# Graph sums on one core: chunk areas of PSUM cleared by ScalarE, destination sums as bf16 products

## The chip, the cores and the metric

The kernel runs on one core of a Trainium2 chip. The metric is device time in microseconds (us) of the core, from launch to end. The engines are named as in the profile: PE (TensorE matmul), PEld (TensorE weight load), DVE (VectorE), ACT (ScalarE), POOL (GpSimd) and SP (SyncE, which issues DMAs).

## The reference, cut to what matters

x has 1250 rows of 1024. There are 40000 edges, each with a source, a destination and a weight. The layer is a residual sum of a graph convolution and a linear attention, and after it a mixture of experts. The change touches the sums over edges of the graph convolution:

```
w_out = segment_sum(edge_w, src); w_in = segment_sum(edge_w, dst)
c = edge_w * rsqrt(w_out[src] * w_in[dst])
deg_out = max(segment_sum(1, src), 1); deg_in = max(segment_sum(1, dst), 1)
xs = x * rsqrt(deg_out); msg = xs[src] * c
agg = segment_sum(msg, dst) * rsqrt(deg_in)
gnn = relu(agg @ W + b)
```

The kernel gets it from an adjacency matrix: entry (dst, src) is the sum of the weights of the edges between the two. Beside it stand four sums: weights and edges by source, weights and edges by destination.

## The kernel before, in words

The 1250 nodes make 10 tiles of 125 (TT), and so 100 blocks of (destination tile, source tile). `build` writes one program per engine by hand; semaphores order them. Each engine works its own list in order.

**Places and scatter.** DVE splits each edge's source and destination into tile and place in the tile (lines 769 to 780) and writes a record of four 4-byte fields into `rec`: source place, destination place, and the weight as two parts whose sum is the weight. From 48.5 us to 546.0 us POOL scatters the records into the DRAM table `rec_d` (line 682), sorted by block, in chunks of 128 edges; unused places hold -1. There are 416 chunks (NCH). Meanwhile PE, DVE and ACT do the attention part.

**Chunk stage.** From 589 us to 886 us PE does two things in turn. The product of the normalised x with the graph weight W runs as 20 row tiles (n = 0 to 19), each of 8 steps ("slots") of three products (`three`, lines 1220 to 1222; the operands are split in two parts hi and lo). From tile 2 on, `between(s)` puts groups of four chunks (CG = 4, 104 groups) behind the three products: `groups_at` spreads 104 groups over the 144 slots, so that 40 slots have none. For a group k:

- DVE (`one_hots`, line 979) makes two one-hot tiles from the record: `ohd` (128 edges x destination place, with a column of ones at the end) and `ohs` (by source). It works two groups ahead, into one of two buffers.
- ACT (`weighted`, line 537, two chunks) and POOL (line 692, two chunks) multiply `ohd` by the weight into `mvt`.
- PE (`chunk_group`, line 1350) clears the group's two PSUM banks with two products of zeros (line 1356, one row of `lower` as weights), adds four products of `ohd` with the record (line 1361: sums by destination, 4 columns), and four of `ohs` with `mvt` (line 1369: the adjacency columns and the sums by source; each is carried out in two passes). The columns that each lands in come from a register. The banks are 4 and 5 for even k, 6 and 7 for odd k.
- DVE adds the two banks to the adjacency matrix `adj` (line 997) and raises `adj_sum`; the clearing of group k waits for the addition of group k - 2.

Within one group DVE's order is: wait for PE's group k, make both one-hots of group k + 2, add the banks of group k. ACT also copies each finished row tile to `ty` (line 554), and in tile n = 9 it and DVE split the next weight slots (lines 484 and 816).

**After the stage** DVE reduces the sums to norms (lines 1003 to 1012), ACT takes roots, and the row tiles come back from DRAM as `yraw`, scaled by the norms (line 572).

Of the kernel before, what the change touches and what calls it, by code (L numbers as in the profile page):

```python
# [5 lines left out]
F32 = mybir.dt.float32  # L6
# [84 lines left out]
def build(nc, x, edges_c, w_c, wmain, bqkv, bg, wr_t, wpre, wgate, wpost, out, debug=None):  # L91
    with ExitStack() as ctx:
# [88 lines left out]
        rec = at(take(EC * 16), [TT, EC, 4], FR, "rec")  # L181
# [17 lines left out]
        rl = at(CST, [128, NCH, 4], FR, "rl")  # L199
        ohd = at(CST + 6656, [128, 2, CG, TT + 1], FR, "ohd")  # L200
        ohs = at(CST + 10688, [128, 2, CG, TT], F32, "ohs")
        mvt = at(CST + 14688, [128, 2, CG, 128], F32, "mvt")
        wt = at(CST + 18784, [128, NCH], F32, "wt")
# [50 lines left out]
        minus = at(EBO + 512, [128, NCH], FR, "minus")  # L254
# [5 lines left out]
        rec_d = dram("rec_d", [128 * NCH, 4], FR)  # L260
# [52 lines left out]
        wt_ok = sem("wt_ok")  # L313
# [161 lines left out]
        def _(act):  # L475
# [162 lines left out]
        def _(pool):  # L638
            steps = Count(pool, pool_step)
            nc.gpsimd.memset(minus[:, :].bitcast(F32), -1.0).then_inc(const_ok, 1)  # L640
# [47 lines left out]
            pool.dma_start(rl[:, :, :], rec_d.rearrange("(p k) f -> p k f", p=128)).then_inc(rl_in, 16)  # L688
            pool.wait_ge(wt_ok, 1)
            for k in range(NGR):  # L690
                pool.wait_ge(ohd_ok, k + 1)
                nc.gpsimd.tensor_tensor(mvt[:, k % 2, 2:CG, 0:TT + 1], ohd[:, k % 2, 2:CG, :].bitcast(F32),  # L692
                                        wt[:, k * CG + 2:(k + 1) * CG, None].broadcast_to([128, CG - 2, TT + 1]),
# [64 lines left out]
        def _(dve):  # L758
# [124 lines left out]
            dve.wait_ge(offs_in, 32)  # L883
            v.memset(vt[:, :, :, 128:129], 1.0).then_inc(at_evac, 1)
# [84 lines left out]
            v.memset(ohd[:, :, :, TT:TT + 1].bitcast(F32), 1.0)  # L969
# [4 lines left out]
            v.tensor_tensor(wt[:, :], rl[:, :, 2].bitcast(F32), rl[:, :, 3].bitcast(F32), ALU.add).then_inc(wt_ok, 1)  # L974

            def one_hots(k):

                for a, oh, done in ((1, ohd, ohd_ok), (0, ohs, ohs_ok)):
                    v.tensor_tensor(oh[:, k % 2, :, 0:TT], iota[:, None, :].broadcast_to([128, CG, TT]),  # L979
                                    rl[:, k * CG:(k + 1) * CG, a:a + 1].bitcast(F32).broadcast_to([128, CG, TT]),  # L980
# [566 lines left out]
```

## Time and profile before

| what | value |
|---|---|
| runs | 1686.37 us median of 3 (1683.57 to 1688.08) |
| profiled execution, own time | 1688.36 us |
| its span | 1686.2 us (2.2 us lie around it) |
| PE busy | 1459.1 us, 87% |
| PEld busy | 1218.8 us, 72% |
| DVE busy | 938.0 us, 56% |
| ACT busy | 383.9 us, 23% |
| POOL busy | 670.1 us, 40% |
| granted TensorE clock, mean | 0.933 of 2.4 GHz |

A busy PE is not a PE at its peak: the profile's ends of matmuls are modelled, and products overlap in it. The distance from the start of one product to the start of the next is therefore read from the timeline, not from the mean duration of one. In the rows below a duration stands beside the start, "x4" joins four instructions that follow one another, and the bracket gives idle time of the engine just before and what ended it.

### The profile page before, as it was taken

Reading aid. Unit: us, or ns where it says so; the run is one execution under the profiler, and the core shown is the slowest. Engines: PE = TensorE matmul, PEld = TensorE weight load, DVE = VectorE, ACT = ScalarE, POOL = GpSimd, SP = SyncE. Lnnn points to the kernel's source line nnn. Section 1 sums busy time; section 2 is a strip of 40 time slices with the busy share of each in tenths; the row PEclk is TensorE's granted clock in tenths of the full one; section 3 lists DMA queues with packets and bytes.
Section 4 is the critical chain, followed back from the end, with each engine's and each line's share of the span. In section 5 each row is a group of like instructions: output and inputs, shape, how many; then the busy total and the mean of one; then the engine's idle time right before and its main releaser. Section 6 shows DMA issues by size and latency. Waiting matters only on the chain.

```text
span 1686.2 us, 22781 instructions
## 1 busy us (share of the span) xinstructions
PE 1459.1 (87%) x7788; PEld 1218.8 (72%) x7788; DVE 938.0 (56%) x1866; ACT 383.9 (23%) x769; POOL 670.1 (40%) x579
## 2 busy tenths in 40 slices
PE   2489989879988699999996999770999999999996
PEld 2367878767878577777774787640978988988984
DVE  7956556556453566776666554484164265356341
ACT  2112011212021122332223000112143243334220
POOL 1688778888787033333331111025021230231210
PEclk9999999989999799999998999755899999999998
DMA  4343233333233300000007343306265575584541
GB/s 143 63 65 52 3 52 34 45 53 52 3 52 33 113 13 14 20 19 14 19 13 189 122 126 117 123 1 202 65 214 142 152 232 146 148 245 138 160 126 33
DMA packets 194285, 149.96 MB, mean 89 GB/s; under 512 B 143290, under 2 KB 154178, under 8 KB 194209
## 3 DMA queue, kind: packets, MB, share of 16 engines
q1 hardware_dynamic: 45400, 108.64, 20.7%
q0 software_dynamic: 146800, 38.82, 14.6%
q10 hardware_dynamic: 2009, 1.51, 0.3%
q8 instruction: 46, 0.75, 0.2%
q14 instruction: 30, 0.25, 0.1%
HBM read 116.24 MB, written 34.91 MB: 90 GB/s over the span
## 4 chain that ended last, share of the span: by engine, by line
PE 76%; DVE 12%; DMA 5%; issue 4%; ACT 1%; POOL 1%; ACTq 0%; SPq 0%; POOLq 0%; DVEq 0%; PEldq 0%
PE P L1220 19%; PE P L1221 19%; PE P L1222 19%; PE P L1369 6%; PE P L1361 3%; PE P L1356 2%; PE P L1463 1%; PE P L1422 1%; DMA bq<-bqkv 1%; DMA yraw<-y_d 1%; PE P L1285 1%; DVE s_lo L816 1%; DVE hits L1140 1%; PE P L1299 1%; DMA attn_d<-sa 1%
## 5 line engine op out<-in xcount | busy, mean ns | idle before, releaser
L682 POOL DMA_INDIRECT rec_d<-rec,place_e x320 | 401.4, 1254 | 138.5 <-issue 138.5
L1220 PE MATMUL P<-s_hi,xt_hi 128*125 128x512 f32 x480 | 205.5, 428 | 3.9 <-DVE s_lo L816 3.9
L1221 PE MATMUL P<-s_lo,xt_hi 128*125 128x512 f32 x480 | 193.4, 403 | 0.0
L692 POOL TENSOR_TENSOR mvt<-ohd,wt 128x252 f32<-128x252 f32 x104 | 101.3, 974 | 230.4 <-DVE ohd L979 230.4
L1222 PE MATMUL P<-s_hi,xt_lo 128*125 128x512 f32 x480 | 192.8, 402 | 0.0
L1220 PE MATMUL P<-ex_hi,s_hi 128*128 128x392 f32 x512 | 176.6, 345 | 5.1 <-PE P L1222 5.1
L1221 PE MATMUL P<-ex_lo,s_hi 128*128 128x392 f32 x512 | 175.2, 342 | 0.0
L1222 PE MATMUL P<-ex_hi,s_lo 128*128 128x392 f32 x512 | 174.5, 341 | 0.0
L750 POOL DMA_INDIRECT out<-arow,places_tok x32 | 41.3, 1290 | 334.8 <-DVE arow L1191 308.4
L1180 DVE TENSOR_TENSOR gf<-sg,P 128x392 f32<-128x392 f32 x32 | 18.0, 563 | 205.8 <-ACT sg L622 205.8
L604 ACT CAST s_hi<-raw 128x512 fp32r<-128x512 f32 x192 | 107.3, 621 | 78.5 <-DMA raw<-wgate 47.3
L1175 DVE TENSOR_TENSOR s_lo<-raw,s_hi 128x512 fp32r<-128x512 f32 x192 | 121.9, 688 | 3.9 <-ACT s_hi L604 3.7
L979 DVE TENSOR_TENSOR ohd<-iota,rl 128x500 fp32r<-128x500 f32 x104 | 71.0, 683 | 91.9 <-PE P L1369 91.6
L537 ACT ACTIVATE mvt<-ohd,wt 128x126 f32<-128x126 f32 x208 | 71.9, 393 | 201.5 <-DVE ohd L979 201.5
L1369 PE MATMUL P<-mvt,ohs 128*125 128x128 f32 x832 | 117.2, 284 | 0.0
L1222 PEld LDWEIGHTS P<-s_hi,xt_lo 128*125 128x125 f32 x480 | 91.7, 191 | 23.5
L1220 PEld LDWEIGHTS P<-s_hi,xt_hi 128*125 128x125 f32 x480 | 92.5, 193 | 21.3 <-DVE xt_lo L838 4.2
L1221 PEld LDWEIGHTS P<-s_lo,xt_hi 128*125 128x125 f32 x480 | 92.3, 192 | 17.0
L1220 PE MATMUL P<-s_hi,g_hi 128*98 128x512 f32 x256 | 103.7, 405 | 0.3 <-PE P L1222 0.3
L1220 PEld LDWEIGHTS P<-ex_hi,s_hi 128*128 128x128 f32 x512 | 96.7, 189 | 8.3 <-issue 8.3
L1221 PE MATMUL P<-s_lo,g_hi 128*98 128x512 f32 x256 | 100.6, 393 | 0.0
L1222 PE MATMUL P<-s_hi,g_lo 128*98 128x512 f32 x256 | 100.4, 392 | 0.0
(242 smaller groups left out, 2826.2 us busy)
## 6 DMA issues: line engine op xcount, KB each, us to landing
raw<-wmain SPq DMA_DIRECT2D x32, 512.0 KB, 5.7
raw<-wpre SPq DMA_DIRECT2D x32, 512.0 KB, 5.4
raw<-wgate SPq DMA_DIRECT2D x32, 512.0 KB, 4.3
raw<-wpost SPq DMA_DIRECT2D x32, 512.0 KB, 4.7
rec_d<-rec,place_e POOLq DMA_INDIRECT x320, 2.6
attn_d<-sa SPq DMA_DIRECT2D x8, 625.0 KB
xin<-x SPq DMA_DIRECT2D x10, 448.0 KB
y_d<-ty SPq DMA_DIRECT2D x20, 224.0 KB
```

Source lines behind the costliest of these rows:

```text
L537: act.activation(mvt[:, k % 2, c, 0:TT + 1], ohd[:, k % 2, c, :].bitcast(F32), ACT.Copy, scale=wt[:, k * CG + c:k * CG + c + 1]).then_inc( ...
L604: act.copy(dst[:, s, :], raw[:, s, :]).then_inc(hi_ok, 1)
L682: pool.indirect_dma_start(out=rec_d, out_offset=bass.IndirectOffsetOnAxis(ap=place_e[:, k:k + 1], axis=0), in_=rec[:, k, :], in_offset=Non ...
L692: nc.gpsimd.tensor_tensor(mvt[:, k % 2, 2:CG, 0:TT + 1], ohd[:, k % 2, 2:CG, :].bitcast(F32), wt[:, k * CG + 2:(k + 1) * CG, None].broadca ...
L750: pool.indirect_dma_start(out=out, out_offset=place(e, a, 1), in_=arow[a][:, :], in_offset=None, bounds_check=T - 1, oob_is_err=False).the ...
L979: v.tensor_tensor(oh[:, k % 2, :, 0:TT], iota[:, None, :].broadcast_to([128, CG, TT]), rl[:, k * CG:(k + 1) * CG, a:a + 1].bitcast(F32).br ...
L1175: v.tensor_tensor(lo[:, q, :], raw[:, q, :], hi[:, q, :].bitcast(F32), ALU.subtract).then_inc(lo_ok, 1)
L1220: mm(out, lh, rh, start=first, stop=False)
L1221: mm(out, lh, rl_, start=False, stop=False)
L1222: return mm(out, ll, rh, start=False, stop=last)
L1361: mm(flat[0:TT, low + TT + 3:][:, bass.ds(spot[c], 4)], ohd[:, p, c, 0:TT], rl[:, k * CG + c, :], start=False, stop=True, skip_group_check ...
L1369: ins = mm(flat[0:TT, low:][:, bass.ds(spot[c], 128)], ohs[:, p, c, :], mvt[:, p, c, :], start=False, stop=True, skip_group_check=True)
```

## The change

- The record is written as eight bf16 values in the same 16 bytes: the weight in fp32 (two values), the weight in three bf16 parts, destination place, source place, zero. POOL makes the weight parts before its scatters (six operations, behind a wait for the edges); DVE writes the places and no longer the weight parts. The sum of the two weight parts (`wt`) is gone: ACT and POOL read the fp32 weight from the record.
- `ohd` is bf16 and 128 wide; its last two columns are zeros. The four products by destination have bf16 operands of 128 weights and 4 columns: three weight parts and the place. They write 128 partitions of PSUM.
- From group 2 on PE no longer clears the banks: ACT copies a tile of zeros (`blank_w`) into both banks after DVE has added them, and PE waits for that (`zero_ok`) in place of `adj_sum`.
- DVE makes `ohd` of group k + 2, then adds the banks of group k, then makes `ohs` of group k + 2.
- The norms are reduced from the new columns: one reduction over three columns in place of two and an addition.

```diff
-        rec = at(take(EC * 16), [TT, EC, 4], FR, "rec")
+        rec_b = at(take(EC * 16), [TT, EC, 8], BF16, "rec_b")
...
-        ohd = at(CST + 6656, [128, 2, CG, TT + 1], FR, "ohd")
+        ohd = at(CST + 6656, [128, 2, CG, 128], BF16, "ohd")
...
+            def cleared(k):
+
+                act.wait_ge(adj_sum, k + 3)
+                act.copy(P[:, 4 + 2 * (k % 2):6 + 2 * (k % 2), 0:2 * BW],
+                         blank_w[:, None, :].broadcast_to([128, 2, 2 * BW])).then_inc(zero_ok, 1)
...
                         if k == 0:
-                            act.wait_ge(wt_ok, 1)
                             weighted(0)
                         if k + 1 < NGR:
                             weighted(k + 1)
+                        if 1 <= k < NGR - 1:
+                            cleared(k - 1)
...
+            pool.wait_ge(edges_in, 64)
+            nc.gpsimd.tensor_copy(rec_b[:, :, 0:2].bitcast(F32), wc[:, :, None])
+            nc.gpsimd.memset(rec_b[:, :, 7:8], 0.0)
+            steps.then(nc.gpsimd.tensor_copy(rec_b[:, :, 2], wc[:, :]))
+            steps.then(nc.gpsimd.tensor_tensor(wc[:, :], wc[:, :], rec_b[:, :, 2], ALU.subtract))
+            steps.then(nc.gpsimd.tensor_copy(rec_b[:, :, 3], wc[:, :]))
+            nc.gpsimd.tensor_tensor(rec_b[:, :, 4], wc[:, :], rec_b[:, :, 3], ALU.subtract).then_inc(rec_w, 1)
+            pool.wait_ge(rec_w, 1)
...
-            steps.then(v.tensor_copy(rec[:, :, 2], wc[:, :]))
-            v.tensor_tensor(rec[:, :, 3], wc[:, :], rec[:, :, 2].bitcast(F32), ALU.subtract)
-            v.tensor_scalar(rec[:, :, 0:2], rec[:, :, 0:2].bitcast(F32), 1.0, None, ALU.add)
...
+            v.tensor_scalar(rec_b[:, :, 5:7], rec_b[:, :, 5:7], 1.0, None, ALU.add)
...
-            v.memset(ohd[:, :, :, TT:TT + 1].bitcast(F32), 1.0)
+            v.memset(ohd[:, :, :, TT:TT + 1], 1.0)
+            v.memset(ohd[:, :, :, TT + 1:], 0.0)
+            v.memset(blank_w[:, :], 0.0)
...
-            v.tensor_tensor(wt[:, :], rl[:, :, 2].bitcast(F32), rl[:, :, 3].bitcast(F32), ALU.add).then_inc(wt_ok, 1)
...
                         if k + 2 < NGR:
-                            one_hots(k + 2)
+                            one_hot(k + 2, 5, ohd, ohd_ok)
                         blocks = adj[:, bass.ds(first[k % RB], CG * BW)].rearrange("p (b c) -> p b c", b=2)
                         dve.wait_ge(adj_sum, k + 2)
                         v.tensor_tensor(blocks, blocks, P[0:TT, 4 + 2 * (k % 2):6 + 2 * (k % 2), 0:2 * BW], ALU.add).then_inc(adj_sum, 1)
+                        if k + 2 < NGR:
+                            one_hot(k + 2, 6, ohs, ohs_ok)
...
-            v.tensor_reduce(nrm[:, 2, :], a4[:, :, :, TT + 5], X, ALU.add)
-            steps.then(v.tensor_reduce(nsc[:, 0, :], a4[:, :, :, TT + 6], X, ALU.add))
-            steps.then(v.tensor_reduce(nrm[:, 3, :], a4[:, :, :, TT + 4], X, ALU.add))
-            v.tensor_tensor(nrm[:, 2, :], nrm[:, 2, :], nsc[:, 0, :], ALU.add)
+            v.tensor_reduce(nrm[:, 2, :], a4[:, :, :, TT + 3:TT + 6], mybir.AxisListType.XY, ALU.add)
+            steps.then(v.tensor_reduce(nrm[:, 3, :], a4[:, :, :, TT + 6], X, ALU.add))
...
-                pe.wait_ge(adj_sum, k + 1)
-                for b in range(2):
-                    mm(P[0:TT, 4 + 2 * p + b, 0:2 * BW], lower[0:1, 0:TT].bitcast(BF16)[:, 0:TT],
-                       ones[0:1, 0:BW // 2].bitcast(BF16)[:, None, :].broadcast_to([1, 2, BW]),
-                       start=True, stop=True)
+                if k < 2:
+                    pe.wait_ge(adj_sum, 2)
+                    for b in range(2):
+                        mm(P[:, 4 + 2 * p + b, 0:2 * BW], lower[0:1, 0:TT].bitcast(BF16)[:, 0:128],
+                           ones[0:1, 0:BW // 2].bitcast(BF16)[:, None, :].broadcast_to([1, 2, BW]),
+                           start=True, stop=True)
+                else:
+                    pe.wait_ge(zero_ok, k - 1)
                 pe.wait_ge(ohd_ok, k + 1)
                 for c in range(CG):
-                    mm(flat[0:TT, low + TT + 3:][:, bass.ds(spot[c], 4)], ohd[:, p, c, 0:TT], rl[:, k * CG + c, :],
+                    mm(flat[:, low + TT + 3:][:, bass.ds(spot[c], 4)], ohd[:, p, c, :], rl_b[:, k * CG + c, 2:6],
                        start=False, stop=True, skip_group_check=True)
```

On PE, where a group begins behind the three products of a slot, before (ISA is the setting of the column register):

```order
L1222 MATMUL P<-s_hi,xt_lo 125x512
L1356 MATMUL P<-ones,lower 125x264 [waits adj_sum]
L1356 MATMUL P<-ones,lower 125x264
L1361 ISA [waits ohd_ok]
L1361 MATMUL P<-rl,ohd 125x4
```

and now (lines of the changed kernel; L1238 is the third product of a slot, L1380 the product by destination):

```order
L1238 MATMUL P<-s_hi,xt_lo 125x512
L1380 ISA [waits ohd_ok,zero_ok]
L1380 MATMUL P<-rl_b,ohd 128x4
L1380 ISA
L1380 MATMUL P<-rl_b,ohd 128x4
```

The two clearing products are gone, and the first product by destination follows the third product of the slot at once, behind two waits.

On DVE, one group of the steady part of the stage, before (`ohd` and `ohs` are the one-hots, `adj` the adjacency matrix):

```order
L979 TENSOR_TENSOR ohd<-iota,rl 128x4x125 [waits ch_mm]
L979 TENSOR_TENSOR ohs<-iota,rl 128x500
L997 ISA [waits adj_sum]
L997 TENSOR_TENSOR adj<-adj,P 125x528
L979 TENSOR_TENSOR ohd<-iota,rl 128x4x125 [waits ch_mm]
```

and now:

```order
L994 TENSOR_TENSOR ohd<-iota,rl_b 128x4x125 [waits ch_mm]
L1013 ISA [waits adj_sum]
L1013 TENSOR_TENSOR adj<-adj,P 125x528
L994 TENSOR_TENSOR ohs<-iota,rl_b 128x500
L994 TENSOR_TENSOR ohd<-iota,rl_b 128x4x125 [waits ch_mm]
```

The addition moved ahead of `ohs`. On ACT, in the same part, now (before, the rows of `mvt` follow one another with nothing between):

```order
L538 ACTIVATE mvt<-ohd,rl_b 128x126 [waits ohd_ok]
L538 ACTIVATE mvt<-ohd,rl_b 128x126
L544 CAST P<-blank_w 128x2x264 [waits adj_sum]
L538 ACTIVATE mvt<-ohd,rl_b 128x126 [waits ohd_ok]
L538 ACTIVATE mvt<-ohd,rl_b 128x126
```

The clearing of the banks stands behind the weighting of the next group on ACT's list.

## Rows read from the trace of the kernel before

**Rows 1.** The page: the chain that ended last, share of the span by engine.
```profile
PE 76%; DVE 12%; DMA 5%; issue 4%; ACT 1%; POOL 1%; ACTq 0%; SPq 0%; POOLq 0%; DVEq 0%; PEldq 0%
```

**Rows 2.** Chunk stage: length, busy us (count) PE, PEld, DVE, ACT, POOL, clock, DMA.
```profile
589.00:886.00 297.00, 295.89 (x1885) 228.69 (x1885) 201.76 (x326) 84.54 (x233) 101.30 (x104) 0.99 0.05 16
```

**Rows 3.** Timeline of PE, some slots: start us, us, instruction.
```profile
705.37 0.43 PE L1356 MATMUL P<-ones,lower 1*125 1x264 bf16 x2
...
707.60 0.40 PE L1222 MATMUL P<-s_hi,xt_lo 128*125 128x512 f32 x1
707.93 0.43 PE L1356 MATMUL P<-ones,lower 1*125 1x264 bf16 x2
...
710.17 0.39 PE L1222 MATMUL P<-s_hi,xt_lo 128*125 128x512 f32 x1
710.40 0.39 PE L1220 MATMUL P<-s_hi,xt_hi 128*125 128x512 f32 x1
```

**Rows 4.** Timeline of the weight loads at one of these groups.
```profile
707.38 0.18 PEld L1222 LDWEIGHTS P<-s_hi,xt_lo 128*125 128x125 f32 x1
707.93 0.19 PEld L1356 LDWEIGHTS P<-ones,lower 1*125 1x125 bf16 x2 [0.37 <-issue]
708.29 0.51 PEld L1361 LDWEIGHTS P<-rl,ohd 128*125 128x125 f32 x4 [0.18 <-issue]
708.73 0.95 PEld L1369 LDWEIGHTS P<-mvt,ohs 128*125 128x125 f32 x8
```

**Rows 5.** By source line: weight loads and register settings, ns min/median/max.
```profile
L1361 PEldq FUSED_REGOPS  x416: 46/46/46, 590.7 to 882.1; - x139
L1361 PEld LDWEIGHTS P<-rl,ohd x416: 183/188/333, 590.8 to 884.3; 128*125 128x125 f32 x139
L1356 PEld LDWEIGHTS P<-ones,lower x208: 127/132/226, 589.2 to 883.7; 1*125 1x125 bf16 x104
L1245 PEld LDWEIGHTS P<-bkt_oh,tri x320: 132/139/231, 38.7 to 494.0; 125*125 125x125 bf16 x160
```

**Rows 6.** Timeline of weight loads: ten 2-byte loads that follow one another.
```profile
403.86 1.14 PEld L1245 LDWEIGHTS P<-bkt_oh,tri 125*125 125x125 bf16 x10 [3.63 <-DVE bkt_oh L788]
```

**Rows 7.** Timelines of DVE and ACT at the group that ends at 707.3.
```profile
707.35 0.68 DVE L979 TENSOR_TENSOR ohd<-iota,rl 128x500 fp32r<-128x500 f32 x1 [0.67 <-PE P L1369]
707.95 0.67 DVE L979 TENSOR_TENSOR ohs<-iota,rl 128x500 f32<-128x500 f32 x1
708.53 0.70 DVE L997 TENSOR_TENSOR adj<-adj,P 125x528 f32 x1
...
708.06 0.69 ACT L537 ACTIVATE mvt<-ohd,wt 128x126 f32<-128x126 f32 x2 [1.39 <-DVE ohd L979]
```

**Rows 8.** By source line, ns min/median/max: copies on ACT, splits on DVE.
```profile
L554 ACT COPY ty<-P x20: 561/586/592, 572.6 to 886.3; 125x512 f32<-125x512 f32 x20
L816 DVE TENSOR_TENSOR s_lo<-raw,s_hi x64: 676/689/741, 88.2 to 725.9; 128x512 fp32r<-128x512 f32 x64
```

**Rows 9.** Timeline of DVE at the start of the chunk stage.
```profile
589.18 0.89 DVE L974 TENSOR_TENSOR wt<-rl 128x416 f32<-128x416 f32 x1
590.00 0.67 DVE L979 TENSOR_TENSOR ohd<-iota,rl 128x500 fp32r<-128x500 f32 x1
591.17 1.08 DVE L979 TENSOR_TENSOR ohd<-iota,rl 128x500 fp32r<-128x500 f32 x1
```

**Rows 10.** Timeline of DVE near the start of the program.
```profile
15.99 3.50 DVE L776 TENSOR_TENSOR oh_d<-iota,tc 125x3200 bf16<-125x3200 f32 x1
19.39 0.46 DVE L778 CAST rec<-wc 125x320 fp32r<-125x320 f32 x1
20.54 0.49 DVE L780 TENSOR_SCALAR rec<-rec 125x640 fp32r<-125x640 f32 x1
20.94 0.20 DVE L781 CAST iotab<-iota 125x100 bf16<-125x100 f32 x1
```

**Rows 11.** Timeline of ACT behind the chunk stage: the first scaling of a row tile.
```profile
897.29 1.15 ACT L572 ACTIVATE y_hi<-yraw,nsc 125x1024 fp32r<-125x1024 f32 x1 [7.55 <-DMA yraw<-y_d]
```

More of the change, by code:

```diff
@@ L197, in build @@
         e_b = at(take(4096), [128, 2, SC], F32, "e_b")
-        rl = at(CST, [128, NCH, 4], FR, "rl")
-        ohd = at(CST + 6656, [128, 2, CG, TT + 1], FR, "ohd")
-        ohs = at(CST + 10688, [128, 2, CG, TT], F32, "ohs")
-        mvt = at(CST + 14688, [128, 2, CG, 128], F32, "mvt")
-        wt = at(CST + 18784, [128, NCH], F32, "wt")
+        rl_b = at(CST, [128, NCH, 8], BF16, "rl_b")
+        ohd = at(CST + 6656, [128, 2, CG, 128], BF16, "ohd")
+        ohs = at(CST + 8704, [128, 2, CG, TT], F32, "ohs")
+        mvt = at(CST + 12704, [128, 2, CG, 128], F32, "mvt")
+        blank_w = at(CST + 16800, [128, 2 * BW], BF16, "blank_w")
         ty = at(CST + 22816, [TT, SC], F32, "ty")
@@ L312, in build @@
         ohs_ok = sem("ohs_ok")
-        wt_ok = sem("wt_ok")
+        zero_ok = sem("zero_ok")
+        rec_w = sem("rec_w")
         mva_ok = sem("mva_ok")
@@ L536, in weighted @@
                 for c in range(CG // 2):
-                    act.activation(mvt[:, k % 2, c, 0:TT + 1], ohd[:, k % 2, c, :].bitcast(F32), ACT.Copy,
-                                   scale=wt[:, k * CG + c:k * CG + c + 1]).then_inc(mva_ok, 1)
+                    act.activation(mvt[:, k % 2, c, 0:TT + 1], ohd[:, k % 2, c, 0:TT + 1], ACT.Copy,
+                                   scale=rl_b[:, k * CG + c, 0:2].bitcast(F32)).then_inc(mva_ok, 1)
+            def cleared(k):
+                act.wait_ge(adj_sum, k + 3)
+                act.copy(P[:, 4 + 2 * (k % 2):6 + 2 * (k % 2), 0:2 * BW],
+                         blank_w[:, None, :].broadcast_to([128, 2, 2 * BW])).then_inc(zero_ok, 1)
             act.wait_ge(phiq_ok, 24)
@@ L687, in _ @@
                 pool.wait_ge(scat[c], 16 * BC * NBLK // 2)
-            pool.dma_start(rl[:, :, :], rec_d.rearrange("(p k) f -> p k f", p=128)).then_inc(rl_in, 16)
-            pool.wait_ge(wt_ok, 1)
+            pool.dma_start(rl_b[:, :, :].bitcast(F32), rec_d.rearrange("(p k) f -> p k f", p=128)).then_inc(rl_in, 16)
             for k in range(NGR):
                 pool.wait_ge(ohd_ok, k + 1)
-                nc.gpsimd.tensor_tensor(mvt[:, k % 2, 2:CG, 0:TT + 1], ohd[:, k % 2, 2:CG, :].bitcast(F32),
-                                        wt[:, k * CG + 2:(k + 1) * CG, None].broadcast_to([128, CG - 2, TT + 1]),
+                nc.gpsimd.tensor_tensor(mvt[:, k % 2, 2:CG, 0:TT + 1], ohd[:, k % 2, 2:CG, 0:TT + 1],
+                                        rl_b[:, k * CG + 2:(k + 1) * CG, 0:2].bitcast(F32).broadcast_to([128, CG - 2, TT + 1]),
                                         ALU.mult).then_inc(mvp_ok, 1)
@@ L883, in _ @@
             dve.wait_ge(offs_in, 32)
+            dve.wait_ge(rec_w, 1)
             v.memset(vt[:, :, :, 128:129], 1.0).then_inc(at_evac, 1)
@@ L973, in _, with one_hot @@
             dve.wait_ge(rl_in, 16)
-            v.tensor_tensor(wt[:, :], rl[:, :, 2].bitcast(F32), rl[:, :, 3].bitcast(F32), ALU.add).then_inc(wt_ok, 1)
[L976 to L980, printed above, removed]
-                                    ALU.is_equal).then_inc(done, 1)
+            def one_hot(k, a, oh, done):
+                v.tensor_tensor(oh[:, k % 2, :, 0:TT], iota[:, None, :].broadcast_to([128, CG, TT]),
+                                rl_b[:, k * CG:(k + 1) * CG, a:a + 1].broadcast_to([128, CG, TT]),
+                                ALU.is_equal).then_inc(done, 1)
             window = [dve.alloc_register(f"window{k}") for k in range(RB)]
             for k in range(2):
-                one_hots(k)
+                one_hot(k, 5, ohd, ohd_ok)
+                one_hot(k, 6, ohs, ohs_ok)
             for n in range(2 * NT):
```

12 lines of the change are left out of this document (6 added, 6 removed).

## The prediction

> **What bounds the kernel now.** I read the chain of waits first. PE carries 76% of it [rows 1], so time is won where PE has less to do, or where what it waits for comes sooner. Then the busy times by stretch for the chunk stage, the only long stage that the change touches: PE is busy 295.89 of 297.00 us, at 0.99 of the full clock (2.4 GHz), DVE 201.76, POOL 101.30, ACT 84.54 [rows 2]. PE sets this stage, and the other engines have room. Then the timeline of PE inside it. Two slots that both hold a group begin 2.56 us apart (705.37 to 707.93); a slot's own products follow one another 0.23 apart (710.17 to 710.40), so a slot without a group takes 3 x 0.23 = 0.69 [rows 3]. 104 groups and 40 empty slots give 104 x 2.56 + 40 x 0.69 = 294 us, which is the stage; so this timeline stands for all of it. A group itself costs 2.56 - 0.69 = 1.87.
>
> What are these 1.87 us? The timeline of the weight loads shows two holes that the page's busy share hides. A load normally starts while the product before it runs: L1222's at 707.38, when L1222 itself starts at 707.60. The load of the first clearing product starts only at 707.93, after 0.37 of idle, and that of the first product by destination at 708.29, after another 0.18 [rows 3, 4]. The loader goes empty on both sides of the clearing products (one row of weights between full ones). The eight loads of L1369 that follow, which stand behind waits and register settings too, have none.
>
> **The clearing products (-58 us).** Without them the first product by destination is an ordinary follower of L1222: it starts 0.23 after it, at 707.60 + 0.23 = 707.83, its weights already there, and the second load starts then. Now the first load starts at 708.29 and the second one load later; four loads take 0.51 with the last lasting 0.19 (median 188 ns), so they are (0.51 - 0.19) / 3 = 0.107 apart, and the second starts at 708.40 [rows 3 to 5]. That is 0.57 saved per group, and 102 groups lose these products: 102 x 0.57 = 58.1. The lower end: the first load behind L1222 stays late as it is today, since it still stands behind semaphores. Then it starts at 707.93 in place of 708.29, 0.36 per group or 36.7 in all [rows 4]. I take the upper value, because waits and register settings alone make no hole at L1369 [rows 4].
>
> **The products by destination in bf16 (-20 us).** 416 products of 4 columns cost what their loads cost. The load is now of 2-byte values, 128 weights wide, and no row shows one. The trace has a 2-byte load at either end. Ten loads of L1245 (125 weights, all partitions) take 1.14 with the last lasting 0.132, so 0.112 apart [rows 5, 6]: against 0.107 that would be 2 us lost. The two of L1356 (125 weights, one partition) take 0.19 with 0.13 for the last, 0.06 apart [rows 4, 5]: 416 x (0.107 - 0.06) = 19.6 won. The floor is the register setting before each product, 46 ns [rows 5]: 25.4 won. I take 0.06. That is a choice: L1245 is nearer in partitions, but width is what the new load has and both rows lack, so neither measures it, and I keep 0.112 as a rival.
>
> On this the Trainium skill, "TensorE: Matmul & The Clock Gate", section "Weight-path perf modes", has a rule: loads of exactly 128 weights that are not fp32 are read faster, about twice as fast as measured there. By it a load would take an estimated 0.107 / 2 = 0.054 and the sum would be 2.5 us lower; by the row of L1245 it would be 22 higher. No run here shows such a load.
>
> **What the clearing costs on ACT (nothing on the path).** ACT writes 528 values per partition to two banks. No row shows ACT writing PSUM; the nearest, a copy of 512 from PSUM, takes 0.586 [rows 8], and I take 0.6. Per group ACT then has 0.69 of weighting [rows 7] and 0.6, which is 1.3 against a new average of 2.07 per group (below). What covers its latency: group k has ended when DVE starts at 707.35; `ohd` is ready at 708.03, the addition, now next, at 707.95 + 0.70 = 708.65, ACT's weighting at 708.75, the clearing at 709.35 [rows 7], 2.00 after the group's end. PE asks for it two groups on: 0.69 + 1.11 + 0.69 = 2.49 after that end (1.11 is the new cost of a group, 1.87 - 0.57 - 0.19). About 0.5 is left. If that cover were gone by d, each group would be d later.
>
> **DVE (+3 us).** Its three operations per group are unchanged in kind: a compare from f32 to bf16 costs 3.50 per 3200 [rows 10], 1.1 ns each like `ohd`'s 0.68 per 500 now. They take 708.53 + 0.70 - 707.35 = 1.88 [rows 7]. PE's slot with a group becomes 2.56 - 0.57 - 4 x 0.047 = 1.80, and with its share of empty slots (40 x 0.69 / 104 = 0.27) 2.07 on average. DVE lags by 0.08 in runs of groups and catches up in the empty slots. In tile 9 it also splits a weight slot, 0.689 [rows 8], which is 2.57 per slot: about 6 groups, each 0.5 late, +3. POOL's weighting, 101.30 / 104 = 0.97 [rows 2], keeps 1.1 us of room.
>
> **The edges of the stage (-0.6) and the start of the program (0).** `wt` goes: 590.00 - 589.18 = 0.82 on the path to the first one-hot [rows 9]; the two new memsets are small (0.2 taken). Near the start DVE begins each operation as the last one ends; there it loses 20.94 - 19.39 = 1.55 and gets back one pass of 0.40 (20.54 to 20.94): -1.15 [rows 10]. Against that POOL now works beside it, six operations. The price is in the one compare that POOL's weighting collided with: 1.08 in place of 0.67, so 0.41 each [rows 9], at most 6 x 0.41 = 2.5. I take the middle, about nothing, and keep -1.2 to +1.3. Here a rule speaks against the change: the Trainium skill, "SBUF — State Buffer", section "Who interferes with whom", says that DVE and GpSimd share a port pair, and that an operation of DVE with two SBUF inputs has to wait for a reading one of GpSimd. The trace agrees with it at that 1.08; by it alone the start would be up to 1.3 slower. The scatters behind the six wait for places that DVE makes later in any case. The norms lose an operation or two, but ACT's first scaling waits 7.55 us for a DMA [rows 11], so nothing comes of it.
>
> **Sum.** -58.1 - 19.6 + 3 - 0.6 = -75.3. The profiled execution took 1688.36 by its own time, which gives 1613; it stands 2.0 above the median of the runs, so the forecast is **1611 us** against 1686.37.
>
> **The rivals.**
> - *The 2-byte loads are no faster* (0.112, L1245's row): +21.7, less 2 because DVE no longer lags: **1631**. For it: 125 weights are nearly 128. Chance 0.22.
> - *The hole stays.* The first load behind the two waits cannot be pulled ahead of L1222's end, as at L1356 today: +21.4, **1632**, or 1652 with slow loads. Against it: L1369. Chance 0.14. This is the way in which the change would not do all that it says: products gone, their hole kept.
> - *The clearing is late.* PE reaches group k + 2 before ACT has cleared. From a group's end to the cleared bank is 2.00 by the rows above, and PE gives it 2.49; if signals and the row tile copy (0.586, 18 of them) cost 0.69 more in each group, 0.2 is lost per group, 20 in all: **1631**. Chance 0.08.
> - *Slower: ACT becomes the bound.* If a write of ACT to two banks costs far more than a read, ACT's list sets the stage: 0.69 + X per group and 0.1 for the row tiles. That passes today's 294 / 104 = 2.83 at X = 2.04. At X = 2.5 the stage takes 342, and the kernel is at **1734**. Against it: 2.04 is 3.5 times the nearest row. Chance 0.03.
>
> **How the numbers follow.** The forecast has 0.50, the rivals 0.22, 0.14, 0.08 and 0.03; 0.03 is for what I don't see. The lower end of the range is the floor of the loads (-5.8), no lag in tile 9 (-3) and the full gain at the start (-1.2): 1601, taken as 1600. The upper end takes in the three cases at 1631 and 1632 and nearly reaches both together: 1648. About 0.3% (5 us) is what a measurement of this kernel tells from no change. Every case but the slower one and half of the unseen lies below that: faster 0.95, within it 0.02, slower 0.03.
>
> **What would show it.** Right: slots with a group 1.8 apart in PE's timeline; no idle of the loader before the first product by destination; four of its loads within 0.3 in place of 0.51; the chunk stage near 220 us; ACT's clearing about 0.6; PE waiting for `zero_ok` hardly at all. Wrong: PE idle released by ACT's copy of `blank_w` (the clearing is late, or ACT the bound), loads still 0.11 apart (first rival), a hole of 0.3 before the first of them (second rival), or a granted clock well under 0.99 in this stage.

## The result, and the profile after

| kernel | median, us | runs | ratio to before, 95% interval |
|---|---|---|---|
| before | 1687.22 | 4, 1683.57 to 1689.31 | |
| changed | 1626.50 | 4, 1622.07 to 1627.51 | 0.9637 [0.9612, 0.9663] |

The change saves 60.7 us, where 75.3 were forecast; the time lies in the range given, 15.5 us above the value. The profiled execution took 1625.6 us, its span is 1623.9.

The page's chain of the changed kernel, by engine:

```profile
PE 74%; DVE 14%; DMA 5%; issue 4%; ACT 1%; POOL 1%; ACTq 0%; SPq 0%; POOLq 0%; DVEq 0%; PEldq 0%
```

PE still sets the end [rows 1]. The chunk stage by stretch, columns as in [rows 2]:

```profile
589.00:825.00 236.00, 229.91 (x1681) 182.20 (x1679) 199.67 (x320) 138.05 (x335) 64.06 (x104) 0.99 0.07 20
```

It is 61 us shorter than in [rows 2], the whole gain. The clock is the same. ACT has 54 us more to do. But PE is no longer busy throughout: 229.91 of 236.00 us in place of 295.89 of 297.00, so something now holds PE for six of them at least. Two stretches of PE's timeline show where (L1236 to L1238 are the three products of a slot, L1380 the product by destination, L1388 the adjacency product):

```profile
746.40 0.39 PE L1238 MATMUL P<-s_hi,xt_lo 128*125 128x512 f32 x1
746.63 0.25 PE L1380 MATMUL P<-rl_b,ohd 128*128 128x4 bf16 x4
746.74 1.12 PE L1388 MATMUL P<-mvt,ohs 128*125 128x128 f32 x8
...
748.16 0.40 PE L1238 MATMUL P<-s_hi,xt_lo 128*125 128x512 f32 x1
748.40 0.51 PE L1380 MATMUL P<-rl_b,ohd 128*128 128x4 bf16 x4
748.97 1.13 PE L1388 MATMUL P<-mvt,ohs 128*125 128x128 f32 x8
...
804.53 0.40 PE L1238 MATMUL P<-s_hi,xt_lo 128*125 128x512 f32 x1
804.77 0.25 PE L1380 MATMUL P<-rl_b,ohd 128*128 128x4 bf16 x4
804.88 1.12 PE L1388 MATMUL P<-mvt,ohs 128*125 128x128 f32 x8
...
806.30 0.40 PE L1238 MATMUL P<-s_hi,xt_lo 128*125 128x512 f32 x1
806.76 0.57 PE L1380 MATMUL P<-rl_b,ohd 128*128 128x4 bf16 x4
807.38 0.81 PE L1388 MATMUL P<-mvt,ohs 128*125 128x128 f32 x5
```

The groups at 746.63 and 804.77 are as forecast or better: the first product by destination 0.23 or 0.24 behind L1238, the first adjacency product 0.11 behind that, the next slot 1.77 later (748.40). The group at 748.40 takes 0.57 from its first product by destination to the adjacency, and the one at 806.76 comes 0.46 behind L1238 and takes 0.62. The timeline of the weight loads at an undisturbed group and at these two:

```profile
746.62 0.17 PEld L1380 LDWEIGHTS P<-rl_b,ohd 128*128 128x128 bf16 x4 [0.27 <-issue]
...
748.40 0.43 PEld L1380 LDWEIGHTS P<-rl_b,ohd 128*128 128x128 bf16 x4 [0.27 <-issue]
...
806.75 0.49 PEld L1380 LDWEIGHTS P<-rl_b,ohd 128*128 128x128 bf16 x4 [0.50 <-issue]
```

Undisturbed, four loads take 0.17 with the last lasting 0.096 (median), so they are 0.025 apart; at 748.40 and 806.75 they are 0.11 and 0.13 apart. All that the profile gives as the reason is "issue". The instructions of PE's sequencer, which sets registers and stands at waits ahead of the engine, are to be found under the source lines (PEldq; ns min/median/max, first and last start):

```profile
L1380 PEldq FUSED_REGOPS  x416: 46/46/46, 589.3 to 822.5; - x139
L1380 PEld LDWEIGHTS P<-rl_b,ohd x416: 95/96/105, 589.4 to 823.1; 128*128 128x128 bf16 x139
...
L1394 PEldq TENSOR_LOAD <-poff x26: 1102/1106/1683, 573.8 to 814.3; - x26
...
L1395 PEldq FUSED_REGOPS  x52: 125/155/183, 575.2 to 816.1; - x52
```

L1380's settings, one for each of a group's four products, show how far ahead it is. Its source line in three windows, for the groups at 746.63, 748.40 and 806.76:

```profile
L1380 PEldq FUSED_REGOPS  x4: 46/46/46, 745.5 to 745.9; - x4
...
L1380 PEldq FUSED_REGOPS  x4: 46/46/46, 748.1 to 748.6; - x4
...
L1380 PEldq FUSED_REGOPS  x4: 46/46/46, 806.7 to 807.0; - x4
```

At the undisturbed group all four begin 0.7 us or more ahead of the first product. At the two slow groups the first begins 0.3 and 0.1 ahead of it, and the others come one by one, 0.12 to 0.28 apart, between the products.

What held the sequencer at 806.76? At every fourth group (`spots_of`) it reads 16 column registers from SBUF: 1.1 us, then two settings. Between 804.5 and 807 the source lines place one such load at 805.0 and its settings from 806.1: just ahead of the slow group. The kernel before had the same load at the same places:

```profile
L1375 PEldq TENSOR_LOAD <-poff x26: 1101/1103/1294, 574.5 to 873.0; - x26
```

There it cost nothing, as the numbers under the next table show. The spacing of all groups gives the account. Over the 102 groups that ACT clears, I add up what lies over 0.235 (start of L1238 to start of L1380) and over 0.115 (L1380 to L1388):

| groups of the changed kernel | number | L1238 to L1380 | L1380 to L1388 | lost in all, us |
|---|---|---|---|---|
| undisturbed | 57 | 0.236 | 0.114 | 0.0 |
| with a register load | 25 | 0.442 | 0.545 | 15.9 |
| others, clear ended under 0.8 ahead of the product | 20 | 0.239 | 0.350 | 4.8 |

Before, a group took 0.69 (707.60 to 708.29 [rows 3, 4]) and 0.457 (mean of the groups), with a register load or without. So 102 x (0.69 + 0.457 - 0.35) = 81.3 us were to be had, 20.7 were lost, and 60.6 are left: the gain (60.7 by the medians; the stage alone, as measured below, gets 59.7 shorter).

The 15.9 us are of two kinds. Four of the 25 loads (k = 36, 48, 88, 100) took 1.56 to 1.68 us in place of 1.10, and their groups lost 5.6 us; the other 21 lost 10.3, 0.49 each. Why those four took longer was not tried. At three of them the profile names another engine: it puts PE's idle time, 1.9 us in all, down to DVE's one-hot. Rows of DVE, of the load and of PE at the first of the three:

```profile
668.29 0.68 DVE L994 TENSOR_TENSOR ohd<-iota,rl_b 128x500 bf16<-128x500 f32 x1 [0.50 <-PE P L1388]
...
L1394 PEldq TENSOR_LOAD <-poff x1: 1683/1683/1683, 669.0 to 669.0; - x1
...
671.36 0.62 PE L1380 MATMUL P<-rl_b,ohd 128*128 128x4 bf16 x4 [0.65 <-DVE ohd L994]
```

That one-hot was done at 668.97, 2.4 us before the product; the load ran until 670.7.

The group at 748.40 is of the third kind. ACT's timeline has its clear, and under that stands the clear's source line with the wait that the profile puts on it:

```profile
747.47 0.60 ACT L544 CAST P<-blank_w 128x528 f32<-128x528 bf16 x1
```

```profile
L544 ACT CAST P<-blank_w x102: 587/603/605, 593.5 to 821.4; 128x528 f32<-128x528 bf16 x102
...
  PE P L1380: 0.4, 1
```

The clear takes the 0.6 forecast and ends at 748.07, 0.33 ahead of the product, and the first of the group's settings starts there (748.1 above). By the profile PE waited for a clear once, 0.4 us. That is the trap: the loss of a late clear, too, stands under "issue".

### The profile page after: what moved, and what is told of

The parts are those of the page before. It is cut to its first block, busy times and chain, and to the rows that moved or that the text cites. A ratio compares the mean times of both kernels' runs of the same rounds, so it can differ in the third digit from the quotient of the medians.

```text
span 1623.9 us, 22578 instructions
## 1 busy us (share of the span) xinstructions
PE 1387.7 (85%) x7584; PEld 1168.4 (72%) x7584; DVE 942.0 (58%) x1863; ACT 437.4 (27%) x871; POOL 645.0 (40%) x585
## 4 chain that ended last, share of the span: by engine, by line
PE 74%; DVE 14%; DMA 5%; issue 4%; ACT 1%; POOL 1%; ACTq 0%; SPq 0%; POOLq 0%; DVEq 0%; PEldq 0%
PE P L1236 20%; PE P L1237 20%; PE P L1238 20%; PE P L1388 7%; PE P L1482 2%; PE P L1441 1%; DMA bq<-bqkv 1%; DMA yraw<-y_d 1%; DVE s_lo L830 1%; PE P L1301 1%; PE P L1380 1%; DVE hits L1156 1%; PE P L1315 1%; DMA attn_d<-sa 1%; PE P L1261 1%
## 5 line engine op out<-in xcount | busy, mean ns | idle before, releaser
L699 POOL DMA_INDIRECT rec_d<-rec_b,place_e x320 | 405.4, 1267 | 133.3 <-issue 133.3
L1236 PE MATMUL P<-s_hi,xt_hi 128*125 128x512 f32 x480 | 203.6, 424 | 3.9 <-DVE s_lo L830 3.9
L1237 PE MATMUL P<-s_lo,xt_hi 128*125 128x512 f32 x480 | 191.5, 399 | 0.0
L1238 PE MATMUL P<-s_hi,xt_lo 128*125 128x512 f32 x480 | 191.3, 399 | 0.0
L1236 PE MATMUL P<-ex_hi,s_hi 128*128 128x392 f32 x512 | 176.7, 345 | 5.1 <-PE P L1238 5.1
L1237 PE MATMUL P<-ex_lo,s_hi 128*128 128x392 f32 x512 | 175.2, 342 | 0.0
L1238 PE MATMUL P<-ex_hi,s_lo 128*128 128x392 f32 x512 | 174.6, 341 | 0.0
L708 POOL TENSOR_TENSOR mvt<-ohd,rl_b 128x252 f32<-128x252 bf16 x104 | 64.1, 616 | 197.6 <-DVE ohd L994 197.6
L1388 PE MATMUL P<-mvt,ohs 128*125 128x128 f32 x832 | 117.9, 285 | 2.4 <-ACT mvt L538 0.2
L1238 PEld LDWEIGHTS P<-s_hi,xt_lo 128*125 128x125 f32 x480 | 90.5, 189 | 23.2
L1236 PEld LDWEIGHTS P<-s_hi,xt_hi 128*125 128x125 f32 x480 | 91.2, 190 | 20.7 <-DVE xt_lo L852 4.2
L1236 PE MATMUL P<-s_hi,g_hi 128*98 128x512 f32 x256 | 103.7, 405 | 0.3 <-PE P L1238 0.3
L1388 PEld LDWEIGHTS P<-mvt,ohs 128*125 128x125 f32 x832 | 99.5, 188 | 5.7 <-issue 0.9
L1237 PEld LDWEIGHTS P<-s_lo,xt_hi 128*125 128x125 f32 x480 | 91.1, 190 | 16.7
L1236 PEld LDWEIGHTS P<-ex_hi,s_hi 128*128 128x128 f32 x512 | 96.8, 189 | 8.3 <-issue 8.3
L1237 PE MATMUL P<-s_lo,g_hi 128*98 128x512 f32 x256 | 100.6, 393 | 0.0
L1238 PE MATMUL P<-s_hi,g_lo 128*98 128x512 f32 x256 | 100.4, 392 | 0.0
L538 ACT ACTIVATE mvt<-ohd,rl_b 128x126 f32<-128x126 bf16 x208 | 71.9, 393 | 97.7 <-DVE ohd L994 97.4
```

Of the source, the lines that this page charges most:

```text
L1236: mm(out, lh, rh, start=first, stop=False)
L1237: mm(out, lh, rl_, start=False, stop=False)
L1238: return mm(out, ll, rh, start=False, stop=last)
L1388: ins = mm(flat[0:TT, low:][:, bass.ds(spot[c], 128)], ohs[:, p, c, :], mvt[:, p, c, :], start=False, stop=True, skip_group_check=True)
```

## The experiments

In all of them the chunk stage is measured from the first adjacency product to the last; what lies outside it came to 1387 to 1397 us of the span from one profile to the next, and this noise is in the times and not in the stage. Two ends of the scale (source line of the adjacency product, before and in the second execution of the changed kernel, below):

```profile
L1369 PE MATMUL P<-mvt,ohs x832: 272/273/555, 591.7 to 885.3; 128*125 128x128 f32 x167
```

```profile
L1388 PE MATMUL P<-mvt,ohs x832: 272/273/573, 597.4 to 831.2; 128*125 128x128 f32 x167
```

That is 293.6 us before and 233.8 changed (233.9 in the profile above). Theory A: with PE's work per group shorter, its sequencer is no longer far enough ahead to hide the register loads and the column settings. The rivals stand in the expectations.

| kernel | median, us | ratio to before | stage, us | lost in groups, us |
|---|---|---|---|---|
| changed (first, second time) | 1626.5, 1631.5 | 0.9637, 0.9675 | 233.9, 233.8 | 20.7, 20.7 |
| e1 clear on PE | 1648.4 | 0.9791 [0.9756, 0.9826] | 256.8 | 44.1 |
| e12 clear on ACT alone | 1633.3 | 0.9689 [0.9656, 0.9721] | 240.9 | 28.3 |
| e2 loads 125 wide | 1633.6 | 0.9702 [0.9678, 0.9726] | 236.1 | 22.8 |
| e3 32 registers | 1649.5 | 0.9786 [0.9752, 0.9819] | 251.9 | 33.8 |
| e6 8 registers | 1619.8 | 0.9608 [0.9583, 0.9633] | 224.3 | 11.2 |
| e5 4 registers | 1619.6 | 0.9612 [0.9590, 0.9635] | 222.9 | 10.0 |
| e4 registers once | 1612.7 | 0.9572 [0.9544, 0.9601] | 215.4 | 2.9 |
| e7 clear later | 1644.5 | 0.9741 [0.9709, 0.9772] | 247.7 | 34.1 |
| e8 clear first | 1623.9 | 0.9631 [0.9610, 0.9652] | 226.9 | 13.9 |
| e9 4 registers, clear first | 1610.2 | 0.9568 [0.9538, 0.9598] | 217.9 | 5.4 |
| e11 registers once, clear first | 1613.4 | 0.9575 [0.9547, 0.9603] | 217.6 | 5.0 |

Stage less loss is 212.5 to 213.6 us in every row but e3 (218.1), so the spacing of the groups accounts for the stage throughout.

### What each half of the change is worth

**e1**, the clear back on PE for every group, all else as changed:

```diff
-                if k < 2:
-                    pe.wait_ge(adj_sum, 2)
+                if True:
+                    pe.wait_ge(adj_sum, max(k + 1, 2))
```

> The clearing goes back to PE (two products of zeros per group behind adj_sum, ACT clears nothing); the bf16 products by destination stay. Theory A (PE's sequencer): in the changed kernel an undisturbed group costs 0.35 us from L1238's start to the first product of L1388, before the change 0.69 + 0.46 = 1.15; of these 0.80 the loads made about 0.34 and the clearing 0.46. 21 us of the 81 are given back at groups where the sequencer is late (16 at the 25 groups with a register load, 5 at 20 groups whose banks are cleared shortly before). With the clearing back on PE that cover returns, so 102 x 0.46 = 46.4 are lost and 21 won: about 1652 us. The forecast's own split (0.57 for the clearing, 0.19 for the loads): 58 lost, 3 won, about 1682.

1648.4 us: theory A, not the forecast's split. PE's timeline of one group (L1236 is here the third product, L1371 the clear, L1378 and L1386 the group):

```profile
747.33 0.40 PE L1236 MATMUL P<-s_hi,xt_lo 128*125 128x512 f32 x1
747.66 0.39 PE L1371 MATMUL P<-ones,lower 1*128 1x264 bf16 x2
747.99 0.25 PE L1378 MATMUL P<-rl_b,ohd 128*128 128x4 bf16 x4
748.10 1.12 PE L1386 MATMUL P<-mvt,ohs 128*125 128x128 f32 x8
```

From the third product to the first product by destination it is 0.66, from there to the adjacency 0.11, and the 25 groups with a register load have nearly the same (means 0.660 and 0.170): while PE clears, its sequencer has time to catch up.

**e12**, the other half alone: the clear on ACT (and DVE's new order), with one-hots of 4-byte values, 125 wide; left out are the weights, ones are summed in their place:

```diff
-        ohd = at(CST + 6656, [128, 2, CG, 128], BF16, "ohd")
+        ohd = at(CST + 6656, [128, 2, CG, TT + 1], FR, "ohd")
...
-                    mm(flat[:, low + TT + 3:][:, bass.ds(spot[c], 4)], ohd[:, p, c, :], rl_b[:, k * CG + c, 2:6],
+                    mm(flat[0:TT, low + TT + 3:][:, bass.ds(spot[c], 4)], ohd[:, p, c, 0:TT], ones[:, 0:4].bitcast(FR),
```

> The clear on ScalarE alone, with the products by destination on 4-byte values, 125 wide, as they were before (left out: the weights, ones are summed in their place). The other half alone, bf16 with the clear on TensorE, gave a stage of 256.8 us in place of 293.6. Forecast's split: the bf16 loads are worth 19.6, so 1646 us with this kernel. Theory A (four 4-byte products cost 0.457 in place of 0.115 in each of 102 groups, but behind them 0.34 more of a register load is hidden, and clears are no longer late): 233.9 - 20.7 + 102 x 0.34 + 25 x 0.30 = 255 us of stage, 1648 us, and groups with a load lose less than 0.35 each. Theory E (the two parts and the losses simply add): 233.9 + 102 x 0.34 = 268.6, 1661 us.

1633.3 us, lower than any of the three said. The timelines of PE and of its loader (L1237 third product, L1379 product by destination):

```profile
752.53 0.39 PE L1237 MATMUL P<-s_hi,xt_lo 128*125 128x512 f32 x1
752.76 0.49 PE L1379 MATMUL P<-ones,ohd 128*125 128x4 f32 x4
753.11 1.12 PE L1387 MATMUL P<-mvt,ohs 128*125 128x128 f32 x8
```

```profile
752.30 0.18 PEld L1237 LDWEIGHTS P<-s_hi,xt_lo 128*125 128x125 f32 x1
752.53 0.63 PEld L1379 LDWEIGHTS P<-ones,ohd 128*125 128x125 f32 x4
```

The 4-byte load starts 0.23 behind L1237's, while L1237 still runs, so the four products take 0.35 and not the 0.457 they took behind a clear. That is where my 0.34 per group was too much; it is 0.24. And only 4.1 of the 28.3 us are stalls (28.3 - 102 x 0.237): the longer group hides most of them. So the clear alone is worth 52.7 us of stage, the bf16 products alone 36.8 (e1), the two together 59.7. Behind the clear the bf16 products bring 7.0. About half of the 29.8 us by which the sum is too high lies in undisturbed groups (0.378 saved per group in e1, 0.559 in e12, 0.797 with both, so 14 us); the other half are the stalls, 20.7 us with both and 1.4 and 4.1 with one.

**e2**, bf16 loads of 125 weights in place of 128:

```diff
-                    mm(flat[:, low + TT + 3:][:, bass.ds(spot[c], 4)], ohd[:, p, c, :], rl_b[:, k * CG + c, 2:6],
+                    mm(flat[0:TT, low + TT + 3:][:, bass.ds(spot[c], 4)], ohd[:, p, c, 0:TT], rl_b[:, k * CG + c, 2:6],
```

> The products by destination stay bf16, but load 125 columns of ohd in place of 128. If the full width makes the load fast, four loads go back to about 0.11 apart: +0.33 at the 57 undisturbed groups, next to nothing at the 25 with a register load (their four products are already 0.55 apart in all), +0.1 at the 20 late ones: 21 us, about 1648 us. If two bytes are enough: no change, 1626.5 us.

Between the two, and by the stage, 2.2 us longer, nearer to no change. The loads did get slower, by the source line and by the loader's timeline:

```profile
L1380 PEld LDWEIGHTS P<-rl_b,ohd x416: 132/136/182, 588.2 to 823.9; 128*125 128x125 bf16 x139
```

```profile
750.90 0.18 PEld L1238 LDWEIGHTS P<-s_hi,xt_lo 128*125 128x125 f32 x1
751.13 0.48 PEld L1380 LDWEIGHTS P<-rl_b,ohd 128*125 128x125 bf16 x4
```

136 ns and (0.48 - 0.136) / 3 = 0.115 apart, against 96 ns and 0.025. But here, too, the first load starts while L1238 runs, and groups with a stall don't notice, so an undisturbed group loses 0.08 (0.23 and 0.20) and the stage 2.2 us. The width of 128 is what makes the load fast, and little of it reached the time.

### Where the 20.7 us went

**e3**, 32 registers at a time, half the loads: `RB = 8` in place of 4.

> Column registers are loaded for eight groups at a time in place of four, on PE (32 registers, 13 loads) and on DVE. Theory A: each load stops PE's sequencer for 1.1 us plus the settings and costs 0.64 us of PE, so half of 16 us goes: about 1618.5 us; if a load's cost grew with its registers, less. Theory B (the 14 us that the forecast lacks come from DVE and ACT, which run late in runs of groups; the register load only stands beside it): no more than 2 us, about 1625.

Wrong in sign: 1649.5, where theory A had 1618.5. **e4**, registers loaded for group 0 alone: `if k == 0` in place of `if k % RB == 0`; left out are the right columns.

> PE loads its column registers once, before group 0, and uses them for all groups, so most chunks land in the wrong columns of the chunk area (left out: the right columns); everything else is as in the changed kernel. Theory A: the loads' 16 us go, about 1610.5 us. Theory B: DVE and ACT are as late as before, about 1625 us.

1612.7, 2 above theory A and 12 below theory B. But e4 takes away more than loads: L1380's settings fall from 416 to 16, since the registers no longer change. **e6** and **e5** take 8 registers in every second group and 4 in each, on PE alone. e5's edit (e6 has 2 in place of 1):

```diff
-                pe.reg_load(spots, poff[0:1, k * CG:(k + RB) * CG])
+                pe.reg_load(spots, poff[0:1, k * CG:(k + 1) * CG])
...
-                        if k % RB == 0:
+                        if k % 1 == 0:
```

> The same with 8 registers in every second group (52 loads). Theory A: a load takes an estimated 0.59, with its settings 0.90, of which 0.12 are more than the lead: 52 x 0.12 = 6.2 us in place of 15.9, 1616.8 us. Theory B: 52 x 0.64 = 33 in place of 16, 1644 us. It also says whether the eight-group loads were slower through TensorE's stall or through VectorE's, which is left as it was here.

> TensorE's registers loaded in each group, 4 at a time (104 loads), in place of 16 in every fourth group; VectorE's own load as it was. The loads measured so far: 1.10 us for 16 registers, 2.13 for 32, so 0.064 for a register and 0.08 besides; 4 take an estimated 0.34, and with the two settings behind a load (0.31) the sequencer is held 0.65 in place of 1.41. Theory A (the sequencer runs some 0.78 ahead of its engine, 1.41 less the 0.64 that a group with a load lost, and a stall shorter than that costs nothing): the 15.9 us of the groups with a load go, 1610.6 us. Theory B (a load throws the lead away whatever its size, 0.64 for each): 104 x 0.64 in place of 25 x 0.64, 1677 us.

Source lines of the load in e3, e6 and e5:

```profile
L1394 PEldq TENSOR_LOAD <-poff x13: 2127/2132/2640, 578.0 to 825.1; - x13
```

```profile
L1394 PEldq TENSOR_LOAD <-poff x52: 587/590/1143, 578.4 to 814.0; - x52
```

```profile
L1394 PEldq TENSOR_LOAD <-poff x104: 327/332/519, 571.2 to 807.5; - x104
```

The time of a load grows with its registers (0.33, 0.59, 1.10, 2.13 us for 4, 8, 16, 32), so e3 halved the count at twice the price, in stalls too long to hide; 25.3 of its 33.8 us stand in the 12 groups with a load, 2.1 each. Short loads are hidden: the stage falls by 11.0 (e5) and 9.6 (e6), and theory B (each load costs the same, whatever its size) falls with it. By the medians the two are alike, 9 and 3 us above theory A; by the account e5's loss of 10.0 lies in groups with a late clear, and the 69 groups whose clear was in time, each with a load of its own, lose 0.04 us in all. e3 is 5 us longer than its losses explain; DVE's own load, doubled with it, was not tried apart.

### The late clears

**e7** puts the sum behind both one-hots, as before the change; **e8** ahead of both, with ACT's clear ahead of its multiplications. e8's edit on DVE and ACT:

```diff
+                        v.tensor_tensor(blocks, blocks, P[0:TT, 4 + 2 * (k % 2):6 + 2 * (k % 2), 0:2 * BW], ALU.add).then_inc(adj_sum, 1)
                         if k + 2 < NGR:
                             one_hot(k + 2, 5, ohd, ohd_ok)
-                        v.tensor_tensor(blocks, blocks, P[0:TT, 4 + 2 * (k % 2):6 + 2 * (k % 2), 0:2 * BW], ALU.add).then_inc(adj_sum, 1)
...
+                        if 1 <= k < NGR - 1:
+                            cleared(k - 1)
                         if k + 1 < NGR:
                             weighted(k + 1)
-                        if 1 <= k < NGR - 1:
-                            cleared(k - 1)
```

> VectorE's order as it was before the change, both one-hots ahead of the sum, so that the sum and ScalarE's clear come one comparison (0.69 us) later. Theory A (groups lose what the clear comes late, and need it 0.33 us ahead of the first product by destination): with the gaps between clear and product in the changed kernel's trace, each shortened by 0.69, the groups lose 13.9 us in all, 9.1 more than now: 1635.6 us, and up to 1640.4 where none of the 4.8 was counted in it. Theory C (the late groups are late through the one-hot or the multiplication, not through the clear): same or faster than 1626.5.

> The sum ahead of the one-hot on VectorE, and the clear ahead of the multiplications on ScalarE, so that the clear comes some 0.6 us earlier and the one-hot 0.6 later. Theory A: the 4.8 us of the 20 groups with a late clear go, 1621.7 us. Rival D: what was late in the clear is late in the multiplications instead (one-hot 0.6 later, then 0.6 on GpSimd or 0.69 on ScalarE, of which the adjacency products wait): 1626.5 or up to 20 x 0.6 = 12 us slower, 1638.

e7's stage is 13.8 us longer (9.1 to 13.9 were expected), e8's 7.0 shorter (4.8 expected), both the way of the clear; theory C and rival D fall. The medians move by 18.0 and 2.6, the outside noise in them. In e8 the groups without a load lose 0.0 but for four (3.2) at the end of row tile 9 and just behind it, and those with a load lose 10.7 in place of 15.9. Of these 5.2 us, 1.5 are at four groups that had a late clear as well; the rest was not followed up. How a clear that is in time for PE costs something, the settings at 748.1 show: PE's sequencer stands at the wait for `zero_ok` until the clear ends, and the settings of four products, which it otherwise does ahead, come out one by one. e4 is the test of it: there 21 clears again end only 0.33 to 0.36 ahead of their product, and the four products still take 0.11, for with no settings left to do a late start of the sequencer costs nothing. In e5, with the settings, such groups take 0.36 to 0.53.

### Both repairs

**e9** is e5 and e8 together, **e11** e4 and e8 (right columns left out), **e10** the changed kernel again on the same chip.

> Both repairs at once: registers loaded 4 at a time in each group, and sum, one-hot, one-hot on VectorE with the clear ahead of the multiplications on ScalarE. The length of the chunk stage, from its first adjacency product to its last, was 233.9 us in the changed kernel, 222.9 with the small loads, 226.9 with the clear first. In the run with small loads the 9.9 us that were left lay in groups with a late clear; the run with the clear first kept 3.2 of that. Theory A (the two losses are separate): 222.9 - 9.9 + 3.2 = 216.2 us of stage, 17.7 less than the changed kernel, 1608.8 us. Rival: the one-hot and the multiplications, 0.6 us later, come out behind the faster groups, and the stage stays near 222.9: 1615.5 us or more.

> The changed kernel once more, on the chip of these runs, as the measure for the others: 1626.5 us. What lies outside the chunk stage came to between 1387 and 1397 us in the profiles so far, so a median between 1622 and 1632 says nothing new.

> The bound: registers loaded once (left out: the right columns, so the sums land in wrong places), with the clear first. Theory A: the stage was 215.4 us with one load, of which 2.9 were still lost in groups; at most those go, 212.5 to 215.4 us, 1605 to 1608 us. If it comes out no better than the run with small loads and the clear first, nothing of the loads is left there.

e9: 1610.2 us (5 runs, 1607.8 to 1617.4), against 1631.5 (5 runs, 1627.3 to 1633.1) for the changed kernel beside it: 21 us less, 15.9 of them in the stage (233.8 to 217.9). The stage is 1.7 us above theory A's 216.2 and well below the rival's 222.9. It is the fastest version here that computes everything. Two neighbouring groups of it, the second with a register load of its own like every other:

```profile
745.76 0.39 PE L1238 MATMUL P<-s_hi,xt_lo 128*125 128x512 f32 x1
746.00 0.25 PE L1380 MATMUL P<-rl_b,ohd 128*128 128x4 bf16 x4
746.11 1.12 PE L1388 MATMUL P<-mvt,ohs 128*125 128x128 f32 x8
...
747.52 0.40 PE L1238 MATMUL P<-s_hi,xt_lo 128*125 128x512 f32 x1
747.76 0.26 PE L1380 MATMUL P<-rl_b,ohd 128*128 128x4 bf16 x4
```

e11's stage is 217.6, as long as e9's, so nothing of the loads is left in e9. 5.2 of e9's 5.4 us are lost by six groups (k = 44 to 49) at the end of tile 9, where DVE also splits weights, and just behind it. e11 was expected at 212.5 to 215.4 and is 2.2 us longer than e4, in the same place: there the earlier clear does not pay.

## Why the prediction was right, and which step failed

The direction, the path and the two gains were right, and the value is 15.5 us low. That the range holds the time is in part luck: its upper end comes from slow loads, which did not come, from the hole, which cost nothing, and from clears that are late in every group, where 57 of 102 groups lost nothing. The stage did not come near the 220 us named as a sign: it is 236 in the window of [rows 2].

- **Clearing products, -58.1.** Right in size. Against an undisturbed group of before (0.69 + 0.457) e12's takes 0.233 + 0.355: 0.56 per group, where the prediction had 0.57.
- **bf16 loads, -19.6.** Right in direction, a little small: 0.025 apart and not 0.06, and 0.588 - 0.351 = 0.24 per group, 24 us. The floor that I named, 46 ns of setting per product, is no floor: the sequencer does settings ahead (745.5 for 746.63). The Trainium skill's rule, "TensorE: Matmul & The Clock Gate", "Weight-path perf modes", is that 128 weights which are not fp32 load about twice as fast. e2 agrees on the width, not on the size: 96 ns at 128 weights and 136 at 125 are a factor of 1.4 for one load, and by spacing it is 4.6 (0.025 and 0.115).
- **The failed step** is the sum itself: it prices PE's engine and its loader, and leaves out PE's sequencer but for the 46 ns. "Waits and register settings alone make no hole at L1369" was read at a group before the change, where they were covered. The term that is missing is +15.9 for register loads and +4.8 for late clears: -57 - 24 + 20.7 = -60. The load stood in the trace of before, 26 times 1.1 us, with no one waiting for it.
- **Late clears.** The prediction counted 0.5 of slack from cleared bank to PE's product; its rival has signals and a row tile copy take 0.69 more in each group, so that 0.2 is lost per group. 20.7 / 102 is 0.2 as well, and 1631 is near the time, but the rival was not it: three quarters were register loads, and the clear had to be early for the sequencer, not for the engine.
- **The hole stays.** The loader's idle time ahead of the first product by destination did stay (0.27, against the sign I had named), and costs nothing: the product still starts 0.24 behind L1238. With 125 weights (e2) there is no such hole.
- **DVE's lag in tile 9, +3.** In e4, without the other losses, all groups together lose 2.9, and five at the end of tile 9 and just behind it account for 2.8.
- **ACT as the bound** did not come: 0.603 per clear, 138 of 236 us busy. The -0.6 at the edges and the 0 at the start can't be told within the 1387 to 1397 that lie outside the stage.

## What to carry to other kernels

When an edit shortens an engine's work between two waits, list also what its sequencer does there (register loads, settings, waits): work that costs nothing in the trace of before may have been hidden by exactly what the edit removes. Split such work into pieces shorter than the sequencer's lead, as e5 did. The gains of two edits on the same path need not add: here 52.7 and 36.8 made 59.7.

## What the runs showed of the hardware that was not expected

- A wait that ended 0.33 to 0.35 us before the product still cost 0.34 us where settings stood behind it (ten groups of the changed kernel: 0.45 from L1380 to L1388 in place of 0.115), and nothing where none did (21 groups of e4); the profile puts this on "issue".
- POOL's multiplication became faster, 616 ns in place of 974 (101.30 / 104 [rows 2]). It is not the bf16 one-hot: in e8, with bf16, it takes 977 again. Source lines of the changed kernel and of e8:

```profile
L708 POOL TENSOR_TENSOR mvt<-ohd,rl_b x104: 607/609/976, 589.4 to 820.9; 128x252 f32<-128x252 bf16 x104
```

```profile
L708 POOL TENSOR_TENSOR mvt<-ohd,rl_b x104: 967/977/981, 593.7 to 819.2; 128x252 f32<-128x252 bf16 x104
```

  What differs is DVE's operation beside it: the addition in the changed kernel, the one-hot `ohs` before, in e7 (976) and in e8. The Trainium skill, "SBUF — State Buffer", "Who interferes with whom", says that a DVE operation with two SBUF inputs contends with a reading one of GpSimd; the one-hot has two, the addition reads one of its inputs from PSUM, and the trace agrees. The prediction had DVE waiting; in the stage the one-hot keeps its 0.67 and POOL takes 0.36 longer.
- POOL's scatters moved the record in far fewer packets, at no gain (1267 ns per scatter, 1254 before). The DRAM table also went from the type FR to plain fp32 with the change; which of its parts did it was not tried. Queue rows of the page, before and changed:

```profile
q0 software_dynamic: 146800, 38.82, 14.6%
```

```profile
q0 software_dynamic: 23600, 38.82, 11.4%
```
